# Attention's last steps: the seventh group's router and choice issued ahead of the eighth group's attended sums and moments

## What was changed

In the steps that have no scores (from step 8 on), TensorE issues the router of group g-2 ahead of the attended sums of group g-1, and VectorE issues the choice and the count of group g-2 ahead of the residual and the moments of group g-1. Only step 8 has both groups, so the order differs there alone; no instruction is added or removed. ScalarE's and GpSimd's programs are the same.

```diff
--- before.py
+++ after.py
@@ -1594,10 +1594,12 @@
                     turn_routed(g - 2, 1)
                 if has(g):
                     scores(g)
+                if has(g - 2) and not has(g):
+                    router(g - 2)
                 if has(g - 1):
                     attended(g - 1, 0)
                     attended(g - 1, 1)
-                if has(g - 2):
+                if has(g - 2) and has(g):
                     router(g - 2)
                 if has(g):
                     values(g, 1)
@@ -2068,11 +2070,14 @@
                     lower_weights(0)
                 if has(g):
                     scale_scores(g)
+                if has(g - 2) and not has(g):
+                    choose(g - 2)
+                    count(g - 2)
                 if has(g - 1):
                     add_attended(g - 1, 0)
                     add_attended(g - 1, 1)
                     routed_stats(g - 1)
-                if has(g - 2):
+                if has(g - 2) and has(g):
                     choose(g - 2)
                     count(g - 2)
                 if has(g - 1):
```

## What the kernel has to compute

```python
h = h + attn(layernorm(h))            # laplacian attention: attn weights @ v
def ffn(x):                           # h = h + ffn(layernorm(h))
    logits = einsum('bsd,ed->bse', x, w_router)       # 8 experts
    top_vals, top_idx = top_k(logits, 2)
    rw = softmax(top_vals)
    ...                               # each expert: down(silu(gate(x)) * up(x))
    out = sum(rw[..., None] * sel, axis=2)
    ...                               # layer norm, gain and bias
```

## Baseline

| | before |
|---|---|
| median of 3 runs | 1057.95 us (1057.58 to 1059.45) |
| the profiled execution's own time, and its span | 1057.85 us, 1056.1 us |
| mean granted TensorE clock | 0.949 |
| busy share of the span: TensorE, VectorE, ScalarE, GpSimd | 88%, 81%, 67%, 66% |
| attention's steps end and the experts begin | about 600 to 674 us |
| TensorE busy and granted clock, 600 to 610 us | 8.90 of 10 us, 1.00 |
| the same, 620 to 630 us | 6.12 of 10 us, 0.73 |
| the same, 630 to 640 us | 4.90 of 10 us, 0.67 |
| the same, 640 to 650 us | 5.27 of 10 us, 0.50 |
| GpSimd busy, 630 to 640 and 640 to 650 us | 8.23 and 8.17 of 10 us |
| chain of waits from 639 to 669 us | GpSimd's indirect stores, one after the other |
| indirect stores of rows, all groups | 64, mean 1215 ns |

### Profiler output for the unedited kernel

How to read it: one execution, slowest core, us unless ns; L and a number is a source line. 1 busy time by engine, 2 the same in 40 slices (tenths; PEclk the granted TensorE clock), 3 DMA queues, 4 the chain that set the end, 5 groups by cost and what they waited for, 6 DMA issues and landing times.

```text
span 1056.1 us, 22315 instructions
## 1 busy us (share of the span) xinstructions
PE 924.6 (88%) x5934; PEld 814.0 (77%) x5934; DVE 854.8 (81%) x2100; ACT 709.6 (67%) x1661; POOL 696.6 (66%) x750
## 2 busy tenths in 40 slices
PE   4979999999999999999799972499999999999900
PEld 3779998999999999999667762388878888878800
DVE  1568999999999999999788877477877778778748
ACT  1568777878788877676588883266666666666623
POOL 5536886678667866898717768366666666666646
PEclk8999999999999999999999985699999999999965
DMA  9542002000200010012058527133333333333364
GB/s 266 168 144 77 1 2 70 2 1 1 71 1 2 1 26 2 11 61 60 25 160 265 153 68 256 59 52 51 56 51 51 54 53 51 55 51 51 46 152 142
DMA packets 54770, 75.76 MB, mean 72 GB/s; under 512 B 9367, under 2 KB 46997, under 8 KB 52631
## 3 DMA queue, kind: packets, MB, share of 16 engines
q1 hardware_dynamic: 32926, 49.47, 15.4%
q0 software_dynamic: 16640, 18.53, 10.4%
q10 hardware_dynamic: 5112, 6.59, 2.3%
HBM read 45.38 MB, written 29.14 MB: 71 GB/s over the span
## 4 chain that ended last, share of the span: by engine, by line
PE 70%; DVE 8%; ACT 6%; POOL 6%; DMA 5%; issue 4%; POOLq 0%; SPq 0%; ACTq 0%; DVEq 0%
PE bank L1341 17%; PE bank L1405 9%; PE bank L1641 6%; PE bank L1650 5%; PE bank L1649 4%; PE bank L1667 3%; PE bank L1644 3%; PE bank L1669 3%; PE bank L1668 3%; PE bank L1656 3%; DMA xtok<-in_tok_emb,tokens_s 2%; POOL xrows L1234 2%; PE bank L1389 2%; DVE arena_b L1814 2%; PE bank L1488 2%
## 5 line engine op out<-in xcount | busy, mean ns | idle before, releaser
L1814 DVE SCALAR_TENSOR_TENSOR arena_b<-bank,sml,arena_b 128x304 f32<-128x304 f32 (+2 forms) x384 | 194.2, 523 | 11.5 <-ACT arena_b L811 8.3
L1341 PE MATMUL bank<-xt_hi,w_hi 128*128 128x308 f32 x512 | 161.8, 316 | 2.8 <-ACT arena_b L829 1.4
L1341 PE MATMUL bank<-x_low,w_hi 128*128 128x308 f32 x512 | 155.9, 304 | 0.0
L1341 PE MATMUL bank<-xt_hi,w_lo 128*128 128x308 f32 x512 | 155.6, 304 | 0.0
L2140 DVE TENSOR_TENSOR wd_half_a<-arena_b,wd_half_a 128x256 fp32r<-128x256 f32 x128 | 109.5, 894 | 45.8 <-ACT wd_half_c L1043 39.6
L1271 POOL TENSOR_TENSOR wd_half_b<-arena_b,wd_half_b 128x256 fp32r<-128x256 f32 x64 | 47.2, 737 | 125.1 <-ACT wd_half_b L1043 125.1
L1138 POOL TENSOR_TENSOR y_lo<-arena_b,y_hi 128x308 fp32r<-128x308 f32 x128 | 109.0, 861 | 31.3 <-ACT y_hi L835 31.1
L1144 POOL TENSOR_TENSOR u_halves<-arena_b,u_halves 128x308 fp32r<-128x308 f32 x128 | 107.0, 850 | 34.3 <-ACT arena_b L823 34.3
L1264 POOL DMA_INDIRECT yrows<-arena_a,dest_i x64 | 99.8, 1559 | 14.1 <-issue 11.1
L1341 PEld LDWEIGHTS bank<-xt_hi,w_hi 128*128 128x128 f32 x512 | 96.6, 189 | 6.8 <-DVE arena_b L1814 4.6
L1234 POOL DMA_INDIRECT xrows<-arena_b,slot_i x64 | 77.7, 1215 | 30.8 <-issue 16.9
(11 more groups left out here) (231 smaller groups left out, 2975.6 us busy)
## 6 DMA issues: line engine op xcount, KB each, us to landing
arena_b<-xrows SPq DMA_DIRECT2D x64, 129.5 KB, 2.1
wg_raw<-in_w_gate SPq DMA_DIRECT2D x4, 1024.0 KB, 8.3
yrows<-arena_b SPq DMA_DIRECT2D x1, 3648.0 KB, 21.1
h_all<-seq SPq DMA_DIRECT2D x8, 448.0 KB
w_raw<-in_w_in SPq DMA_DIRECT2D x3, 1024.0 KB, 5.0
arena_b<-in_w_down SPq DMA_DIRECT2D x3, 1024.0 KB, 8.4
wu_raw<-in_w_up SPq DMA_DIRECT2D x2, 1024.0 KB, 7.2
wu_s<-in_w_up SPq DMA_DIRECT2D x2, 1024.0 KB, 8.2
```

The lines of the kernel that those rows point to most:

```text
L1341: mm = pe.matmul(out_, in_half(w, layer, d, slice(c * P, (c + 1) * P)), x[:, d, :], start=(k == 0), stop=(k == len(pairs) - 1))
L1814: dve.scalar_tensor_tensor(acc[:, :, back_:TXT], x[:, :, 0:TXT - back_], conv_w(s // GROUPS, c, tap), acc[:, :, back_:TXT], ALU.mult, ALU. ...
```

## Timing with the edit

Run time stayed within half a per cent, up by 0.39%.

Over 20 runs of each kernel the median is 1061.93 us with the change (1058.96 to 1065.51) against 1058.22 us before (1056.0 to 1060.58). The ratio is 1.0039 with a 95% interval of 1.0029 to 1.0048: slower by about 4.1 us (3.1 to 5.1 us); the two medians lie 3.7 us apart.

What follows compares the result with a forecast made beforehand. The prediction took GpSimd's gapless row stores to set the end: late moments make it wait about 2.6 us, stores move by that and experts by nearly all of it, giving 1060.4 us, range 1059.1 to 1061.3 us.

Steps and rivals of the forecast that it cites:

- Nothing to win from the seventh group's places: GpSimd's stores: group 6's first store at 642.35 us followed the one before after 0.30 us of issue, so no wait to win.
- its slack: Group 7's own routing moves by about 2 us, hidden by some 4 us of slack before its first store.
- The moments come late through the router at the low clock, then choice and count: Step 8: group 7's moments come at about 637.4 us instead of about 634.1 us; GpSimd, free at 634.88 us, waits about 2.6 us.
- The forecast of the slow router: Group 6's router on slow TensorE takes 3.26 us, ending near 631.2 us; at full clock half that, wait 1.2 us.
- All stores behind it move by that: GpSimd's stores after group 7's inverse square root all move by its wait of about 2.6 us.
- by nearly the whole wait: After the last store lands, the experts begin later by nearly all of GpSimd's wait of about 2.6 us.

## Looking back

### Why the prediction was wrong: the direction and the wait were right, what follows the wait was too small

The main cause of the slower kernel is that GpSimd stands idle for the eighth group's moments: 2.74 us in the profile with the change, none before. With the change kept and only the square root of those moments moved behind two more stores, the ratio to the kernel before fell from 1.0039 to 1.0012, and the kernel before with that same move is at 1.0014. So the wait, with what it pushes, is the loss; the reordering has no other cost that these times can tell.

**Nothing to win from the seventh group's places: right.** Its first store was not waiting before (0.30 us of issue ahead of it), and with the change its places lay ready 4.6 us before that store began. That the change brings these places forward was not so: choice and count were done 2.25 us earlier, but the places came 1.5 us later (640.38 us, before 638.87 us), because VectorE's program puts them behind a step that needs the late square root. The eighth group's own places moved by 2.1 us, and its slack hid that, as predicted.

**The moments come late through the router at the low clock, then choice and count: right.** The prediction put the end of the router near 631.2 us, the moments near 637.4 us and the wait at 2.6 us. With the change they are 631.58 us, 637.82 us and 2.74 us, on a profile that runs 0.37 us later from upstream. The forecast of the slow router was the risk in it, since with TensorE's clock back at its full level the wait would have been 1.2 us by the prediction; the router took 3.26 us, at a granted clock of 0.50. TensorE had been busy 2.16 us of the 4 us from 620 us, and the clock fell to its lower level between 624 and 628 us. The Trainium skill, "TensorE: Matmul & The Clock Gate", section "Part 1: The HAM clock gate", says that the default state is throttled and that activity releases the throttle. The fall agrees; a release these rows do not show, for TensorE was busy 7.48 of the 8 us from 628 us on and the clock stayed at 0.50. Putting the router ahead on TensorE alone was enough for a wait of 2.69 us.

**Which half does it.** Choice and count ahead on VectorE alone is worse than both together (1.0062): the moments then wait for a router that itself stands behind the attended sums, and GpSimd waits 4.26 us.

**"All stores behind it move by that", and the experts "by nearly the whole wait": this step failed.** The prediction moved the stores rigidly, at their old durations. But VectorE's subtractions for the experts' weights, 2.28 us each, run beside these stores and lengthen each store that begins while one of them runs, and both moved, by different amounts. The rows of the kernel before:

```profile
638.78 2.28 DVE L1947 TENSOR_TENSOR wg_lo<-wg_raw,wg_hi 128x2048 fp32r<-128x2048 f32 x1
...
639.06 2.99 POOL L1234 DMA_INDIRECT xrows<-arena_b,slot_i  x1 [0.30 <-DVE slot_i L2059]
...
655.13 1.11 POOL L1234 DMA_INDIRECT xrows<-arena_b,slot_i  x1 [0.30 <-issue]
655.19 6.70 DVE L1947 TENSOR_TENSOR wg_lo<-wg_raw,wg_hi 128x2048 fp32r<-128x2048 f32 x3
...
656.55 1.92 POOL L1234 DMA_INDIRECT xrows<-arena_b,slot_i  x1 [0.30 <-issue]
```

Before, the row of five subtractions began 0.06 us after a store had started, which still took 1.11 us, and five stores then took 1.89 to 1.92 us. With the change it began 0.24 us ahead of a store, which took 3.04 us, and four more took 1.89 or 1.90 us. That is 1.1 us more; the single subtraction before them gave back 0.5 us (2.53 us for the store that it met, 2.99 us before). The stretch of 24 stores grew by 3.38 us instead of 2.74 us, and the experts started 3.81 us later in the profile, where the prediction had 2.45 us. With all subtractions moved behind the stores no store took over 1.18 us, and the stretches with and without the change differed by 1.83 us at a wait of 1.86 us: this shows that the surplus comes from the meetings.

The Trainium skill, "SBUF — State Buffer", section "SBUF: two separate sides", says that VectorE and GpSimd arbitrate for a shared pair of ports, held for a whole instruction, and that a VectorE operation with two SBUF inputs takes part against a GpSimd operation that reads SBUF. The traces agree in their timing: in this kernel, the one before and the four trials that kept the subtractions beside the stores, all 34 stores that began while a subtraction ran ended 0.98 to 1.00 us after that subtraction's end, whether it had run for 0.24 us (3.04 us for the store, against 1.12 us by itself), for 0.75 us (2.53 us) or for 1.37 us (1.90 us). That the ports are what holds them is not shown by these runs.

**What the runs leave open.** The median lies 1.53 us above the 1060.4 us forecast: 0.27 us of that is the median before, 1058.22 us over 20 runs instead of 1057.95 us over three; 0.93 us is the stretch, 3.38 us instead of 2.45 us (0.64 us of it from the meetings, 0.14 us from a wait of 2.74 us instead of 2.6 us, the rest from "nearly"); the remaining 0.33 us is open, and by the ratio, 4.1 us (3.1 to 5.1 us), it would be 0.7 us. In the one profile with the change the experts took another 0.8 us from their first block to the end (381.9 us before, 382.7 us after). Their first blocks ran longer at the low clock: it rose 5.0 us after the first block's start before, and 6.0 us after it with the change, in these rows of busy time and clock:

```profile
682.00:684.00 2.00, 2.00 (x5) 1.34 (x4) 0.00 (x0) 0.60 (x1) 0.34 (x1) 0.50 0.25 66
684.00:686.00 2.00, 1.36 (x9) 0.76 (x7) 1.18 (x4) 0.55 (x2) 0.00 (x0) 1.00 0.00 0
```

One microsecond more at a granted clock of 0.50 instead of 1.00 is worth about 0.5 us, as an estimate, so this is not all of the 0.8 us. In the three profiles without the reordering the clock rose 4.4 to 5.0 us after the experts' start, in the five with it or with one half of it 6.0 to 7.5 us after. That goes with the change, but each is a single execution, no run was made for it, and the cause stays open. The wait is not the same in every execution either: 1.86 us where the clock fell later.

### What to carry to other kernels

Before bringing work forward, ask who waits for its result; here nobody did, and the work that it pushed back was an input of the engine that sets the end. In an engine's program order, a small step that waits for another engine, put in the middle of a row of stores, is a place where that engine can be stopped: two stores more ahead of it hid a delay of 2.7 us, at the price of a wait of 1.9 us for work that hung on the small step. When a row of work moves, don't move it rigidly: list what runs beside it on engines that slow each other, since a shift of a fraction of a microsecond can add or save a microsecond.

### What the runs showed of the hardware that was not expected

- Some of VectorE's small instructions took longer beside a store, too: with the change, the small conversions just ahead of the subtractions took 0.40 and 0.33 us (0.20 and 0.19 us before), the second ending at 657.47 us, just behind a store that had ended at 657.44 us; the conversion of the places took 0.48 us beside a store, 0.16 us before.
- A subtraction that starts 0.06 us after a store leaves it at 1.11 us; one that starts 0.24 us ahead of a store makes it 3.04 us. A store that begins during a subtraction ends about 1.0 us after it, in all 34 cases.
- Eight small transposes took 1.77 us or 1.00 us at the same place of the program, as TensorE's clock fell a little earlier or later in that execution, and about 0.7 us of a difference of 0.9 us in GpSimd's wait goes back to it.
